# The first turn of the second attention, made during the last batch of the mixture

### What does this kernel compute?

```python
# first layer, per token: dense mixture over 8 experts (x is 16 x 512 x 128)
probs = softmax(x @ gate_w + gate_b)
h = relu(einsum('bsd,edf->bsef', x, w1) + b1)      # 128 -> 512 for each expert
y = einsum('bsef,efd->bsed', h, w2) + b2
x = layernorm(x + einsum('bse,bsed->bsd', probs, y))
...
xn = _layernorm(x)                                  # input of the second layer
# second layer, attention
q, k, v = split(xn @ Wqkv_w.T + Wqkv_b)             # 16 heads of 8
ctx = causal_attn(q, k, v)
q2 = conv(ctx)
out = causal_attn(q2, k, v) @ out_w.T + out_b
```

### What does the change do?

The buffers that turn 0 of the second attention needs are held from the start of the mixture (at the other side of the memory), and a new class `Front` makes turn 0's part of the old p = -2 during the mixture's last batch. The rest of the buffers are made later by `late`. The loop of the second layer begins at p = -1.

```diff
+class Front:
+    def load_x(self, sp, b):
+        sp.dma_start(self.xt[b % 2][:, :], self.xnt2_d[b * P:(b + 1) * P, :]).then_inc(self.x_loaded[b % 2], 16)
+    def sync_loads(self, sp):
+        self.load_x(sp, 0)
+        self.load_x(sp, 1)
+    def tensor_projection(self, pe):
+        pe.wait_ge(self.x_loaded[0], 16)
+        for k, name in enumerate(("q1", "k1")):
+            nc.tensor.matmul(self.att.bank[k], self.K(name), xt[:, :], start=True, stop=True).then_inc(self.projected, 1)
+    def tensor_values(self, pe):
+        pe.wait_ge(self.copied, 2)
+        for t in range(T):
+            last = nc.tensor.matmul(att.m.bank("v", 0)[:, 0, t * P:(t + 1) * P], xt[:, t * P:(t + 1) * P], self.K("v1"), start=True, stop=True)
+        last.then_inc(att.m.ready, 1)
+    def scalar(self, act):
+        for k in range(2):
+            act.wait_ge(self.projected, k + 1)
+            nc.scalar.activation(att.qk[:, k, :], att.bank[k], ACT.Identity, bias=cols[:, k:k + 1]).then_inc(self.copied, 1)
+    def vector_parts(self, dve):
+        dve.wait_ge(self.att.covers_ready, 5)
+        dve.wait_ge(self.copied, 2)
+        self.att.vector_first()
+    def vector_values(self, dve):
+        self.att.vector_values(dve, 0, self.K("vbias1"))
...
 def mixture: steps
             after()
             experts(NB - 1, 1, lambda e: behind(NB - 2, 0, e))
+            done()
             for e in range(E0):
                 behind(NB - 1, 1, e)
 def mixture: sync
                     for e in range(E0):
                         between(e)
+                        if is_last(m) and e == 3:
+                            front.att.sync_fresh(sp, 0)
+                        if is_last(m) and e == 5:
+                            front.att.sync_parts(sp, 0)
+                def after():
+                    made(sp, xt2_stored, NB - 3)
+                    front.sync_loads(sp)
 def mixture: tensor
                         down(m, n, e)
                         between(e)
+                        if is_last(m) and e == 1:
+                            made(pe, my_copied, m)
+                            front.tensor_projection(pe)
-                steps(pe, ahead, experts, behind)
+                steps(pe, ahead, experts, behind, done=lambda: front.tensor_values(pe))
 def mixture: scalar
                         between(e)
+                        if is_last(m) and e == 1:
+                            front.scalar(act)
 def mixture: gpsimd, after()
+                    made(pool, xn2_ready, NB - 2)
+                    front.pool_setup(pool)
 def mixture: vector
                     if e == 4:
+                        if is_last(m):
+                            front.vector_values(dve)
                         made(dve, route_ready, m)
...
                         between(e)
+                        if is_last(m) and e in CLEARED:
+                            front.att.vector_clear(front.att.fresh[CLEARED[e]])
+                        if is_last(m) and e == 3:
+                            front.vector_parts(dve)
+CLEARED = {2: slice(0, 2), 4: slice(2, 4), 5: slice(4, 6), 6: slice(6, 7)}
...
 def layer1
-                for p in range(-2, len(turns) + 1):
+                for p in range(-1, len(turns) + 1):
...
-                att.pool_setup(pool)
                 routed.pool_setup(pool)
+                for n in range(1, att.n_keys):
+                    att.pool_value(pool, n)
...
-                    if s == VALUES and p == -2:
-                        att.vector_first(dve, att.s.count("k", 0))
...
-                att.vector_clear(att.fresh[:att.cleared(0)])
```

More of the change, by code:

```diff
@@ L1001, with __init__ @@
 class Attention:
-    def __init__(self, ctx, csem, nc, K, ps, bank, name, causal, turns, n_keys):
+    def __init__(self, ctx, csem, nc, K, ps, bank, name, causal, turns, n_keys, side="left"):
         def sb(n, shape, dt=F32):
-            return ctx.enter_context(nc.sbuf_tensor(f"{name}_{n}", shape, dt))
+            return ctx.enter_context(nc.sbuf_tensor(f"{name}_{n}", shape, dt, side=side))
         def sig(n):
@@ L1019, in __init__ @@
         self.nc, self.K, self.bank, self.causal, self.turns = nc, K, bank, causal, turns
+        self.name, self.n_keys, self.ahead = name, n_keys, side == "right"
         self.m = Ring(csem, nc, name + "_m", [ps[:, 0:2, :], ps[:, 2:4, :]])
@@ L1027, in __init__ @@
         self.ka = [sb(f"ka{n}", [P, H // 2, S], BF16) for n in range(n_keys)]
-        self.v = [sb(f"v{n}", [P, T, GAP + H * 32]) for n in range(n_keys)]
+        self.v = [sb("v0", [P, T, GAP + H * 32])]
         self.one = sb("one", [2, S], BF16)
[L1030 to L1035, removed]
         if causal:
@@ L1039, in __init__ @@
             self.kmask = sb("kmask", [P, HALF], BF16)
-            self.cover = sb("cover", [P // PITCH, 2, T, P], BF16)
+            self.cover = self.part[0][0:P // PITCH, :, :].rearrange("r k (t p) -> r k t p", t=T)
             self.covers = sb("covers", [P // PITCH, 2, T, P], BF16)
@@ L1057, in __init__, with late, sb @@
         self.c_copied = sig("c_copied")
+    def late(self, ctx):
+        def sb(n, shape, dt=F32):
+            return ctx.enter_context(self.nc.sbuf_tensor(f"{self.name}_{n}", shape, dt))
+        self.v += [sb(f"v{n}", [P, T, GAP + H * 32]) for n in range(1, self.n_keys)]
+        self.maxima = [sb(f"maxima{n}", [P, groups * HG * T]) for n, groups in enumerate((EARLY, G - EARLY))]
+        self.shift = [sb(f"shift{n}", [groups * HG * T, 2, P], BF16) for n, groups in enumerate((EARLY, G - EARLY))]
+        self.prob = sb("prob", [P, 2, HG, S])
+        self.c = [sb(f"c{n}", [P, S]) for n in range(2)]
+        self.rsum = sb("rsum", [P, T, 2 * HG])
+        self.ctxn = [sb(f"ctxn{n}", [P, T, D]) for n in range(2)]
     def has(self, p):
@@ L1107, in heads, with plan @@
         return range(2) if self.together(s) else range(2 * u, 2 * u + 2)
-    def plan(self, more_m, more_s):
-        for p in range(-2, len(self.turns) + 1):
+    def plan(self, more_m, more_s, turns):
+        for p in turns:
             for s in range(SLOTS):
@@ L1145, in pool_setup, with pool_value @@
             nc.gpsimd.tensor_tensor(self.covers[:, 1], self.covers[:, 1], shift_row, ALU.add).then_inc(self.covers_ready, 1)
[L1146 to L1154, removed]
+            for k in range(2):
+                nc.gpsimd.tensor_copy(self.pick[k][:, :], self.K("pick", k * P, P))
+            nc.gpsimd.tensor_copy(self.qmask[:, :], self.K("qmask"))
+            nc.gpsimd.tensor_copy(self.kmask[:, :], self.K("kmask")).then_inc(self.tables_ready, 1)
+        self.pool_value(pool, 0)
+    def pool_value(self, pool, n):
+        nc, v = self.nc, self.v[n]
+        nc.gpsimd.memset(v[:, :, :], 0.0).then_inc(self.values_cleared, 1)
+        pool.wait_ge(self.values_cleared, 2 * n + 1)
+        nc.gpsimd.memset(v[:, :, GAP:].rearrange("p t (h x) -> p t h x", x=32)[:, :, :, DH:DH + 1], 1.0).then_inc(self.values_cleared, 1)
     def pool_parts(self, pool, p, ready):
-        if p == 0:
-            return
         nc, n = self.nc, 1 + self.turns[p].first
@@ L1164, in pool_parts @@
         pool.wait_ge(self.s.free, ready)
-        pool.wait_ge(self.rows_loaded, 16 * self.loads(p - 1))
+        if p:
+            pool.wait_ge(self.rows_loaded, 16 * self.loads(p - 1))
         nc.gpsimd.tensor_copy(part[0], qk).then_inc(self.parted, 1)
@@ L1200, in sync_rows, with sync_parts @@
         self.sync_fresh(sp, p)
+        self.sync_parts(sp, p)
+    def sync_parts(self, sp, p):
         sp.wait_ge(self.parted, 4 * p + 4)
@@ L1203, in sync_rows @@
             self.query_row(sp, p, r)
-            if self.turns[p].first and p:
+            if self.turns[p].first and (p or self.ahead):
                 self.key_row(sp, p, r)
@@ L1379, in vector_clear, with vector_first @@
             self.nc.vector.memset(x[:, :, :], 0.0).then_inc(self.rows_cleared, 1)
-    def vector_first(self, dve, ready):
-        nc = self.nc
-        dve.wait_ge(self.s.free, ready)
+    def vector_first(self):
+        nc, dve = self.nc, self.nc.vector
         nc.vector.tensor_copy(self.part[0][:, :, :], self.qk[:, :, :]).then_inc(self.parted, 1)
@@ L1391, in vector_first @@
         nc.vector.tensor_tensor(self.part[2][:, :, :], self.rest[:, :, :], self.part[1][:, :, :], ALU.subtract).then_inc(self.parted, 1)
-        self.vector_clear(self.fresh[self.cleared(0):])
     def vector_maxima(self, dve, p, s, u):
@@ L1542, in attend0 @@
         att = Attention(ctx, ctx0, nc, K, ps, bank, "c", False, turns, 3)
+        att.late(ctx)
         CONVOLVE, QUERIES, KEYS, VALUES = (0, 2), 4, 5, 6
@@ L1559, in more_s @@
             return jobs + [(job, p + 2) for slot, job in ((QUERIES, "q"), (KEYS, "k")) if s == slot]
-        att.plan(more_m, more_s)
+        att.plan(more_m, more_s, range(-2, NB + 1))
         edges_ready = sig("edges_ready")
@@ L1625, in _ @@
                 att.pool_setup(pool)
-                for b in range(NB):
+                for n in range(1, att.n_keys):
```

(77 more changed lines are left out.)

### What did one profiled run look like?

How to read it: one execution, slowest core, us unless ns; L and a number is a source line. 1 busy time by engine, 2 the same in 40 slices (tenths; PEclk the granted TensorE clock), 3 DMA queues, 4 the chain that set the end, 5 groups by cost and what they waited for, 6 DMA issues and landing times. The chain is left out here.

```text
span 3537.2 us, 77376 instructions
## 1 busy us (share of the span) xinstructions
PE 3225.2 (91%) x30347; PEld 1871.8 (53%) x30347; DVE 2574.1 (73%) x5108; ACT 2070.9 (59%) x4201; POOL 832.5 (24%) x753
## 2 busy tenths in 40 slices
PE   6887699999999899999999999779999999999998
PEld 6876222222222377777777777535555444444454
DVE  5876788888888366766766766588777777777774
ACT  6774277777777543433433434237667767677776
POOL 3321111110110224323324324123333121111110
PEclk9998699999999999999999999879999999999999
DMA  4100211111111000110100100133222121111111
GB/s 140 31 13 1 61 46 55 55 46 46 52 47 37 26 19 24 35 31 23 38 30 23 38 29 23 29 81 68 59 61 49 48 65 48 44 46 53 42 28 28
DMA packets 180473, 151.89 MB, mean 43 GB/s; under 512 B 44388, under 2 KB 160900, under 8 KB 179972
## 3 DMA queue, kind: packets, MB, share of 16 engines
q1 hardware_dynamic: 172228, 140.43, 14.0%
q0 software_dynamic: 6144, 4.72, 1.0%
q10 hardware_dynamic: 1728, 1.57, 0.2%
HBM read 48.45 MB, written 32.65 MB: 23 GB/s over the span
## 5 line engine op out<-in xcount | busy, mean ns | idle before, releaser
L1409 DVE TENSOR_REDUCE b_maxima<-psum 128x2 f32<-128x1024 f32 (+3 forms) x768 | 773.4, 1045 | 216.8 <-PE psum L1241 208.7
L1347 ACT ACTIVATE b_prob<-psum 128x512 f32<-128x512 f32 (+2 forms) x1536 | 725.2, 525 | 316.7 <-PE psum L1274 304.2
L1409 DVE TENSOR_REDUCE c_maxima<-psum 128x2 f32<-128x1024 f32 x512 | 602.7, 1221 | 117.4 <-PE psum L1235 116.3
L1347 ACT ACTIVATE c_prob<-psum 128x512 f32<-128x512 f32 x1024 | 536.0, 601 | 194.0 <-PE psum L1267 194.0
L2081 PEld LDWEIGHTS psum<-consts_layer,a_hid 128*128 128x128 f32 x4096 | 476.2, 192 | 53.6 <-issue 53.3
L2071 PE MATMUL psum<-a_x1t,consts_layer 128*128 128x512 f32 x1024 | 463.7, 598 | 15.4 <-issue 9.9
L2081 PE MATMUL psum<-consts_layer,a_hid 128*128 128x128 f32 x4096 | 477.8, 274 | 0.0
L2138 ACT ACTIVATE a_hid<-psum,consts_layer 128x512 f32<-128x512 f32 x512 | 348.2, 687 | 213.5 <-PE psum L2071 207.4
L1267 PE MATMUL psum<-b_qa,b_ka 64*128 64x512 bf16 (+3 forms) x2048 | 359.5, 302 | 54.6 <-ACT b_prob L1347 52.1
L1289 PE MATMUL psum<-b_prob,b_v 128*32 128x512 f32 (+3 forms) x4096 | 385.8, 449 | 0.2
L2283 DVE SCALAR_TENSOR_TENSOR a_acc<-psum,a_gprob,a_acc 128x128 f32<-128x128 f32 x512 | 143.8, 343 | 286.5 <-PE psum L2081 274.5
(11 more groups left out here) (399 smaller groups left out, 4327.7 us busy)
## 6 DMA issues: line engine op xcount, KB each, us to landing
b_qa<-b_part SPq DMA_DIRECT2D x192, 128.0 KB
c_qa<-c_part SPq DMA_DIRECT2D x96, 128.0 KB, 2.4
c_ka<-c_part SPq DMA_DIRECT2D x90, 128.0 KB, 2.4
b_ka<-b_part SPq DMA_DIRECT2D x90, 128.0 KB
consts_layer<-layer_in SPq DMA_DIRECT2D x1, 5419.0 KB, 18.8
c_xt<-xnt SPq DMA_DIRECT2D x17, 256.0 KB, 2.8
m_xin<-x SPq DMA_DIRECT2D x16, 256.0 KB, 4.2
xnt<-m_xt SPq DMA_DIRECT2D x16, 256.0 KB, 2.8
```

The source lines that it names most:

```text
L1347: self.nc.scalar.activation(out, src, ACT.Exp, scale=SCALE).then_inc(self.s.free, 1)
L1409: self.nc.vector.reduce_max(out, src, X).then_inc(self.m.free, 1)
```

### How long did it take before?

| | before |
|---|---|
| time, median of 3 | 3534.44 us |
| the profiled execution's own time | 3539.05 us |
| its span | 3537.2 us |
| mean granted TensorE clock | 0.968 |
| PE busy | 3225.2 us (91%) |
| DVE busy | 2574.1 us (73%) |
| ACT busy | 2070.9 us (59%) |
| POOL busy | 832.5 us (24%) |
| TensorE clock granted, 2240 to 2260 / 2260 to 2280 / 2280 to 2300 / 2300 to 2320 us | 1.00 / 0.76 / 0.56 / 0.53 |
| PE busy in the same four stretches of 20 us | 19.68 / 6.62 / 8.40 / 5.83 us |

### Faster or slower?

About level: a run takes 0.44% less time than it did.

The changed kernel takes 3520.38 us (median of 5 runs, 3518.49 to 3520.65) against 3535.65 us (median of 5 runs, 3531.47 to 3538.82; the first three of them gave the 3534.44 us above) for the kernel before: 15.3 us less, ratio 0.9956, 95% interval 0.9943 to 0.9969, which is 11 to 20 us. Its profiled execution took 3519.99 us with a span of 3518.2 us; before it was 3539.05 and 3537.2 us.

What follows compares the result with a forecast made beforehand. It took a serial chain at the hand-over as the path and TensorE as bounding the mixture's last batch: 22.4 - 1.8 (projections) - 1.9 (clear) = 18.7 us less, so 3534.4 - 18.7 = 3515.7 us, predicted as 3516, range 3509 to 3523 us.

Steps and rivals of the forecast that it cites:

- The chain leaves the path: At the hand-over to the second layer: first maxima start about half a microsecond after the block's start, 22.4 us removed.
- Two projections lengthen the last batch: In the mixture's last batch, taken as bound by TensorE: the two added projections cost 1.8 us.
- The gaps before the experts' sums: VectorE waits 5.7 us before an expert's sum, so two clears of 1.76 us each, or the splitting, fit.
- The clear ahead of the eighth expert's sum: The clear after expert 6 doesn't fit, as routing weights already run up to the last sum; costs 1.8 to 2 us.
- The turn from the first maxima on runs as before: From the old 2312.89 us on, the turn should run unchanged, with a similar stretch at the lower clock, only earlier.

### Why was the prediction right, and which step missed?

The main cause of the gain is that a serial chain of 23 us, in which TensorE was busy for 5.4 us, no longer stands between the start of the second layer and its first maxima. Before, the load of x, two projections, the splitting into bf16 parts and the row loads ran one after the other there; the first maxima began 22.96 us after the block. Changed, the chain runs during the mixture's last batch and they begin 0.30 us after the block. With this chain alone put back, and the clearing of seven buffers (VectorE's other work there) left in the mixture, the kernel took 3539.68 us, as much as before within the interval (ratio 0.9997 to 1.0016), and the first maxima again began 22.45 us after the block. With the row loads alone put back they began 9.93 us after it, so these are 9.6 us of the chain; that kernel took 3524.21 us, only 3.8 us more than the changed one, as its trace lacks the clock's losses named below and reached the change 2.1 us sooner.

The prediction was 3516 us, range 3509 to 3523, from 22.4 us removed, 1.8 paid for the projections and 1.9 for a clear: 18.7 us less. Measured were 3520.38 us and 15.3 us less (11 to 20 by the interval). So the time fell into the range, 4.4 us above the forecast, but not every step held. Point by point:

- *The chain leaves the path, worth 22.4 us, with the first maxima half a microsecond after the block's start.* Right: 22.66 us in the traces, and 0.30 us.
- *Two projections lengthen the last batch by 1.8 us, as TensorE bounds it.* Too much: they took 1.71 us of TensorE's row but lengthened the batch by 0.72 us (the time to the block's start was 80.79 us before, and 81.51 us with the projections and without the clear). TensorE had waited 0.79 us for VectorE's normalised input right behind them, so the batch wasn't bound by TensorE without a gap. Its waits in the batch before the change show this.
- *The gaps before the experts' sums hold the splitting or two clears each.* Right: VectorE still waited 1.4 to 2.6 us for TensorE before the sums that follow them. Five clears moved back to the start of the second layer put its first reduce of maxima 10.74 us after the block's start; that kernel took 3523.31 us, 2.9 us more than the changed one.
- *The clear ahead of the eighth expert's sum is not hidden and costs 1.8 to 2 us.* Right: moved alone into VectorE's wait for the router, it gave back 2.01 us up to the block's start. That kernel took 3512.04 us, 8.3 us less than the changed one; in the traces 5.4 us of the distance lie ahead of anything that the move touches.
- *The turn from the first maxima on runs as before, with a similar stretch at the lower clock, only earlier.* This is the step that failed. From the first maxima to the first exponential it did (32.64 against 32.77 us). But 2 us more of the low stretch lay behind that exponential than before, and the granted clock fell once more to 1.2 GHz, for 3.4 us in which TensorE was busy throughout; from the first exponential to the first convolved queries the kernel took 52.65 us against 51.04, and 1.2 of these 1.6 us were lost within those 3.4 us. Of the six profiled kernels the three with that extra fall took 52.38 to 52.65 us and the three without it 50.95 to 51.04 us. Another 0.9 us went by the end of the loop, at a second place where the clock stayed down for 6.8 us instead of 3.4. That the lower clock is the cause is read from where the time was lost, not tested, and why it fell is open.

Counted from a common point ahead of the change to the last convolved queries, the trace gives 22.66 (chain) - 2.73 (projections and clear) - 1.61 and - 0.9 (turns at the lower clock) + 0.13 = 17.55 us. That is near the forecast 18.7 in part by luck, as two errors partly cancel: the projections were priced 1.1 us too high, and the 1.6 to 2.5 us that went with the clock weren't priced at all. The median says 15.3 us, and the difference of 2.3 us is within its interval: the runs of the kernel before spread over 7.4 us (3531.47 to 3538.82), and the profiled one, at 3539.05 us, lies just above the slowest of them.

The rule of the Trainium skill, *DMA: Bandwidth & Descriptors*, section "Rules for kernel authors", to issue a DMA early, compute, and wait for it late, is what was used on the row loads. The trace agrees: issued from 2246.08 us on, under two experts, the row loads had all landed before the block began at 2292.11 us, as the first maxima then waited for a small memset and not for them; put back behind the block's start they held the first maxima up by 9.6 us.

### What carries over to other kernels?

A start-up chain between two stages can be worth nearly its whole length when the stage ahead of it has room: here the chain of 23 us, put back alone, cost 20.6 us from the common point and 19.3 us by the medians. The work of a start is not all worth the same: the seven clears, of 1.76 us each, gave next to nothing by themselves, as they lay beside the chain. When work is put between the steps of an engine that waits for another, read each step's releaser in the new trace: here the additions were free on VectorE where the product still released the sum, and the one clear behind which the sum lost that mark cost 2 us and had a free place some 13 us further on (59.3 against 72.5 us from the common point). Compare such kernels from a common point just ahead of the change, and look at what lies behind its last point too; here profiled runs reached the point up to 7.5 us apart.

### What did the hardware show that was not expected?

The time up to the change varies, and only in part with the clock. The profiled runs reached the last batch between 2203.18 and 2210.70 us, with the same number of matmuls before it; the earliest had the least time at the lower clock up to there (some 113 us), but the latest had 126 us and another with 130 us came 2.7 us before it. All in all one kernel's runs beside each other went from 3533.19 to 3542.65 us; of 14, the longest has the lowest mean clock (0.967) and the shortest the highest (0.971).

GpSimd's casts of the masks took a quarter of their former time in the new place. Timeline of GpSimd before, where VectorE was splitting at the same time (its casts and two-input subtractions from 2297.13 to 2301.06 us):

```profile
2297.14 2.10 POOL L1149 CAST b_pick<-consts_layer 128x128 bf16<-128x128 f32 x2
2299.18 0.72 POOL L1150 CAST b_qmask<-consts_layer 128x64 bf16<-128x64 f32 x1
2299.85 1.31 POOL L1151 CAST b_kmask<-consts_layer 128x64 bf16<-128x64 f32 x1
```

And in the changed kernel, where VectorE was clearing a buffer (2237.19 to 2238.95 us):

```profile
2237.41 0.52 POOL L1156 CAST b_pick<-consts_layer 128x128 bf16<-128x128 f32 x2
2237.89 0.23 POOL L1157 CAST b_qmask<-consts_layer 128x64 bf16<-128x64 f32 x1
2238.07 0.23 POOL L1158 CAST b_kmask<-consts_layer 128x64 bf16<-128x64 f32 x1
```

Together 4.1 us against 1.0 us for the same casts. The Trainium skill, *SBUF — State Buffer*, section "Who interferes with whom", has VectorE take a pair of memory ports that it shares with GpSimd in its two-port modes, which a cast can enter, and hold up GpSimd's reads when it has two inputs in that memory, but not when it has at most one outside those modes. The trace agrees: before, the four casts took 0.83, 1.32, 0.72 and 1.31 us beside VectorE's cast (0.69), subtraction (1.22), cast (0.69) and subtraction (1.22 us), and 0.28, 0.29, 0.23 and 0.23 us beside the clear. It didn't move the time of this kernel, as these casts were not on the path.
